# Cross-attention's row maxima: key pieces of three times 512 and one shared bank for the rests, in place of four pieces of 400

**Profile.** The page is one execution under the profiler, slowest core; times in us unless marked ns, Lnnn a source line. Parts: engine busy times, 40 slices in busy tenths (PEclk is TensorE's granted clock), DMA queues, the critical chain, the costliest instruction groups (busy, mean ns, idle before and its releaser), DMA issues. The chain is left out here.

```text
span 1039.9 us, 25944 instructions
## 1 busy us (share of the span) xinstructions
PE 934.9 (90%) x8720; PEld 463.0 (45%) x8720; DVE 829.6 (80%) x1930; ACT 595.3 (57%) x697; POOL 160.4 (15%) x231
## 2 busy tenths in 40 slices
PE   2749999999389999999999999999999997999998
PEld 1324555555123333333333333333333333888887
DVE  7945667665589999999999999999999953655554
ACT  2414444445316667777777777777777786422221
POOL 7555223333100000000000000000000002300000
PEclk9979999999659999999999999999999997899999
DMA  5361666667753223241423132413232200000000
GB/s 159 124 194 46 231 233 226 230 233 244 194 195 88 40 40 78 41 77 39 77 39 77 39 75 40 77 38 73 42 68 47 40 2 1 1 11 1 10 10 10
DMA packets 55049, 90.68 MB, mean 87 GB/s; under 512 B 8288, under 2 KB 39264, under 8 KB 54616
## 3 DMA queue, kind: packets, MB, share of 16 engines
q1 hardware_dynamic: 55000, 90.04, 33.1%
HBM read 50.46 MB, written 37.98 MB: 85 GB/s over the span
## 5 line engine op out<-in xcount | busy, mean ns | idle before, releaser
L1298 DVE TENSOR_REDUCE x_pmax<-ring 128x1 f32<-128x400 f32 (+1 forms) x1024 | 516.5, 567 | 18.7 <-PE ring L1143 10.8
L1260 ACT ACTIVATE x_probs<-S 128x1024 f32<-128x1024 f32 (+1 forms) x416 | 423.6, 1026 | 159.3 <-PE S L1187 153.7
L1143 PE MATMUL ring<-x_k,x_q 51*128 51x400 bf16 (+1 forms) x1024 | 240.1, 345 | 28.5 <-DMA x_v<-scr_v 11.0
L1163 PE MATMUL U<-x_probs,x_v 128*9 128x256 f32 (+1 forms) x3328 | 258.9, 383 | 0.5 <-ACT x_u L1251 0.3
L1187 PE MATMUL S<-x_q,x_k 54*128 54x256 bf16 (+1 forms) x1664 | 165.2, 277 | 1.0 <-ACT x_probs L1260 0.8
L1143 PEld LDWEIGHTS ring<-x_k,x_q 51*128 51x128 bf16 x1024 | 85.6, 94 | 127.5 <-DVE x_pmax L1298 89.3
L1187 PEld LDWEIGHTS S<-x_q,x_k 54*128 54x128 bf16 (+1 forms) x1664 | 49.3, 96 | 162.9 <-issue 93.0
L791 ACT ACTIVATE s_probs<-S 128x1024 f32<-128x1024 f32 x64 | 51.6, 811 | 80.1 <-PE S L731 78.9
L1508 ACT ACTIVATE e_silu<-S 128x512 f32<-128x512 f32 x64 | 38.3, 598 | 100.9 <-PE S L1443 100.9
L1274 POOL TENSOR_TENSOR x_mparts<-x_nmax,x_zero 128x8 bf16<-128x8 f32 x32 | 6.4, 200 | 533.4 <-DVE x_nmax L1302 533.4
L1163 PEld LDWEIGHTS U<-x_probs,x_v 128*9 128x9 f32 (+1 forms) x3328 | 49.7, 89 | 80.0 <-issue 77.6
(11 more groups left out here) (172 smaller groups left out, 880.5 us busy)
## 6 DMA issues: line engine op xcount, KB each, us to landing
scr_ks<-c_k SPq DMA_DIRECT2D x48, 400.2 KB, 6.6
x_k<-scr_ks SPq DMA_DIRECT2D x64, 300.2 KB
scr_v<-c_v SPq DMA_DIRECT2D x8, 936.0 KB, 7.8
x_v<-scr_v SPq DMA_DIRECT2D x32, 234.0 KB
c_ctx<-in_ctxT SPq DMA_DIRECT2D x8, 800.5 KB, 6.5
e_wd<-scr_ks_self SPq DMA_DIRECT2D x8, 384.0 KB, 4.3
x_q<-scr_qs SPq DMA_DIRECT2D x64, 48.0 KB
scr_qs_self<-x_k SPq DMA_DIRECT2D x10, 256.0 KB, 3.8
```

The source lines that it names most:

```text
L1143: pe.matmul(ring[r][:, 0:CW[c]], qb[g][rows, j, qt * P:(qt + 1) * P], kb[g][rows, j, CO[c]:CO[c] + CW[c]], start=True, stop=True)\
L1163: mm = pe.matmul(U[32 * t:32 * t + VW, 0:T], vv[g][0:m, kt, t, :], probs[0:m, (g * KT + kt) % 4, par, j * T:(j + 1) * T], start=(kt == 0), ...
L1260: act.activation(probs[0:m, u % 4, :, :], S[0:m, u % 2, :, :], ACT.Exp)\
L1298: dve.tensor_reduce(pmax[:, par, 2 * j + qt, c:c + 1], ring[r][:, 0:CW[c]], AX.X, ALU.max).then_inc(drained, 1)
```

**Timings so far.**

| what | value |
|---|---|
| time, median of 3 runs | 1042.48 us (1040.18 to 1046.12) |
| the profiled execution | 1041.73 us, span 1039.9 us |
| PE busy in the span | 934.9 us (90%) |
| DVE busy | 829.6 us (80%) |
| ACT busy | 595.3 us (57%) |
| reductions of the ring, x1024 | 516.5 us busy |
| exponentials, x416 | 423.6 us busy |
| ring matmuls, x1024 | 240.1 us busy |

**Task.**

```python
Q = split_heads(query @ wq + bq)          # 8 x 16 x 256 x 8
K = split_heads(key @ wk + bk)            # 8 x 16 x 1601 x 8
V = split_heads(value @ wv + bv)
scores = einsum('bhqd,bhkd->bhqk', Q, K) / sqrt(8)
attn = softmax(scores + log(weights + 1e-20)[:, None, None, :])
out = einsum('bhqk,bhkd->bhqd', attn, V)  # then @ wo + bo
```

**Patch.** The row pass takes three pieces of 512 keys, each a whole bank; the 65 keys left over are computed for the two heads (`j`) and two query tiles (`qt`) of one half of the partitions (`par`) into one bank, side by side, by four matmuls, and one reduction with four results takes them. A group has 24 jobs of 512 and 2 jobs of 4 x 65 at its end: 26 for 32. The schedule spreads the group's `XA` jobs over the units by the same formulas, which gives two jobs to each of the 13 units. The final reduction of `pmax` stays over four columns a row.

```diff
-XA = 2 * 2 * TT * CH
+RW = 512
+RC = S2 // RW
+RT = S2 - RC * RW
+XA = 2 * 2 * TT * RC + 2
 def cross_banks():
-    return [(j, qt, c, par) for j in range(2) for qt in range(TT) for c in range(CH) for par in range(2)]
+    return [(j, qt, c, par) for j in range(2) for qt in range(TT) for c in range(RC) for par in range(2)] + \
+           [(None, None, RC, par) for par in range(2)]
...
-        pmax = sb("pmax", [P, 2, 2 * TT, CH])
+        pmax = sb("pmax", [P, 2, 2 * TT, RC + 1])
...
                     rows = slice(HALF * par, HALF * par + KROWS)
-                    pe.matmul(ring[r][:, 0:CW[c]], qb[g][rows, j, qt * P:(qt + 1) * P],
-                              kb[g][rows, j, CO[c]:CO[c] + CW[c]], start=True, stop=True)\
-                      .then_inc(filled, 1)
+                    if c < RC:
+                        pe.matmul(ring[r][:], qb[g][rows, j, qt * P:(qt + 1) * P],
+                                  kb[g][rows, j, RW * c:RW * (c + 1)], start=True, stop=True)\
+                          .then_inc(filled, 1)
+                        return
+                    for n in range(2 * TT):
+                        j, qt = divmod(n, TT)
+                        mm = pe.matmul(ring[r][:, RT * n:RT * (n + 1)], qb[g][rows, j, qt * P:(qt + 1) * P],
+                                       kb[g][rows, j, RW * RC:S2], start=(n == 0), stop=(n == 2 * TT - 1),
+                                       skip_group_check=True)
+                    mm.then_inc(filled, 1)
...
                     dve.wait_ge(filled, use + 1)
-                    dve.tensor_reduce(pmax[:, par, 2 * j + qt, c:c + 1], ring[r][:, 0:CW[c]], AX.X,
-                                      ALU.max).then_inc(drained, 1)
+                    if c < RC:
+                        dve.tensor_reduce(pmax[:, par, TT * j + qt, c:c + 1], ring[r][:], AX.X,
+                                          ALU.max).then_inc(drained, 1)
+                    else:
+                        dve.tensor_reduce(pmax[:, par, :, c],
+                                          ring[r][:, 0:2 * TT * RT].rearrange("p (n k) -> p n k", k=RT), AX.X,
+                                          ALU.max).then_inc(drained, 1)
```

**After the run.** Faster: a run takes 2.3% less time than it did.

The changed kernel takes 1019.45 us (1018.33 to 1019.96, 4 runs) against 1043.85 us (1040.18 to 1046.12, 4 runs) of the kernel before on the same chip: ratio 0.9772, 95% interval 0.9747 to 0.9797, 24.4 us less.

A forecast was written before the change was run, and what follows sets the result against it. The prediction took VectorE's reductions to bound cross-attention: six fewer a group save 13 to 17 us, less 2 to 5 us coming back, about 11 us off, so 1031 us, with a range of 1023 to 1041 us.

The forecast's parts named there:

- VectorE as the pace: In cross-attention, VectorE's reductions set the pace: VectorE busy 194.84 of 200 us, while TensorE's 194.22 includes waiting.
- The fixed cost: On VectorE, 66 to 87 ns an instruction; six fewer save 0.40 to 0.52 us a group, 13 to 17 us.
- What comes back: In cross-attention, TensorE and VectorE nearly even, three-bank ring hides less, rests may leave VectorE dry: 2 to 5 us off.
- Two prices of TensorE: TensorE's unit in cross-attention grows from 1.08 to 1.15 us; eight small matmuls of the rests cost some 0.09 us apiece.
- the way to a slower kernel: In cross-attention, rests hold TensorE up 0.8 us a group, 26 us against 15 saved: about 1053 us; chance of slower 0.07.

**Why the direction was right and the gain twice the forecast.**

**VectorE as the pace: right.** The prediction took VectorE's reductions as what sets the pace of cross-attention. Putting six reductions a group back, with the same banks, matmuls and schedule, cost 12.5 us (1029.41 us against 1040.24 us of the kernel before, a ratio of 0.9892, where the change stands at 0.9772). That can only be if they lie on the path.

**The fixed cost: right in kind, its upper bound wrong.** It took 66 to 87 ns of fixed cost an instruction, 13 to 17 us in all. It is 64 ns (481 ns for 400 columns and 598 ns for 512, from start to start, 1.04 ns a column), 0.37 us a group with the shared bank of rests, 12 us in all. The upper bound came from reading 505 ns a reduction inside the stage as the cost of a reduction. It was 481 ns of reduction and some 20 ns of waiting for TensorE.

**What comes back: the step that failed.** The prediction said that with longer pieces TensorE and VectorE would be nearly even, that a ring of three banks would hide less, and took 2 to 5 us off for it and for the rests, which left 11 us of the 13 to 17. It had no term for waiting in the kernel before that could go away. Some waiting did come, 0.41 us a group at two places, the larger one behind the maxima; but more went, and the sum fell by 0.31 us a group, some 10 us over 31 groups. The first batch gained about 1.3 us more, about half of which differs from run to run. With the fixed cost, 11.5 us over the same 31 groups, that makes some 22 of the 23.3 us by which the stage became shorter.

**The main cause** is thus in two halves. VectorE has six reductions fewer a group, 0.37 us; and it waits 0.31 us less a group for TensorE to fill the ring. The second half stems from what a unit holds. Before, a unit with two pieces of 400 was 2 x 0.481 = 0.96 us of work for VectorE and 1.08 us for TensorE; such a unit let the ring run low, and the next unit with three pieces could not make up for it, as only three banks exist to work ahead in (four of the five reductions over 70 ns late stand at the first place behind such a unit; the part of the three banks in it is argued, not tested). After, each of the units but the last carries 2 x 0.598 = 1.20 us for VectorE, and TensorE takes 1.09 us for it when it does not wait. That TensorE's unit was what VectorE waited for is shown by shortening it in the kernel before: with the values multiplied for half of the queries (0.34 us in place of 0.55) the reductions came every 481 ns, the period fell from 17.07 to 16.46 us, and the kernel took 1019.44 us in one run, against 1043.01 us. The new split also depends on how the jobs are laid out: with 3, 1, 3, 1 jobs a unit in place of two each, 0.57 us a group of waiting came back, and the kernel took 1033.56 us. That layout parts the pairs of jobs that run side by side, so it doesn't show what evenness alone is worth.

**Two prices of TensorE were too high.** Its unit was to grow from 1.08 to 1.15 us by longer matmuls; it takes 1.09 us, as the two jobs run side by side. And the eight small matmuls of the rests were priced at some 0.09 us apiece; all eight take 0.39 us between the scores and the values of their unit. So the way to a slower kernel, rests that hold TensorE up by 0.8 us a group, didn't come about, and the last unit of a group costs no waiting.

**A price that would have hit the time for the wrong reason.** The Trainium skill's "VectorE: DVE Perf Modes", in the section on the TRN2 errata, gives a VectorE instruction that reads PSUM 120 cycles of 0.96 GHz on top of its elements. Six of those are an estimated 0.75 us a group, 24 us in all, the measured gain. But putting the six back costs half of that. The duration of one reduction carries a like term (566 ns for 400 columns, 149 ns over 400 cycles); in a row the next starts before it has ended, and 64 ns is what an instruction costs.

**Still open:** pieces of 512 and the even schedule came together. Moving the third piece of 400 behind the values, the one other order that was tried, brought nothing (ratio 0.9989, 0.9969 to 1.0009), which leans towards the length of the pieces; but its units still held two or three, and no run had pieces of 400 with an even number in each unit.

**What to carry to other kernels.**

Where instructions of an engine overlap, busy time and idle time hide small waits: compare the start-to-start interval inside the stage with the one where the engine runs alone, and take the difference for waiting, not for cost. When two engines take nearly as long as each other and share a short ring, compare their times unit by unit: here a unit that held 0.96 us of the pacing engine's work, for which the other engine took 1.08 us, lost time that the fuller units didn't give back. Fewer, longer pieces, the same number in each unit, helped at both ends; the runs don't part the two.

**What the runs showed of the hardware that was not expected.**

- A ring matmul of 512 columns on one half of the partitions takes TensorE's unit as long as a pair on both halves: 1.09 us with one job and with two. Likewise two of the four heads' value matmuls, each on its own 32 columns of the array, took 0.53 us where all four took 0.55.
- With the values shortened in the kernel before, TensorE's granted clock fell to half in the first part of the stage: 0.64 from 330 to 360 us, with TensorE busy 29.10 of 30 us, 0.50 from 360 to 390 us, with TensorE busy in all of them, and 1.00 again from 420 us on but for shorter drops, as the one that leaves 0.94 from 450 to 480 us (windows of that run):

```profile
330.00:360.00 30.00, 29.10 (x254) 9.44 (x252) 25.16 (x53) 17.89 (x19) 0.81 (x4) 0.64 0.34 66
360.00:390.00 30.00, 30.00 (x248) 9.75 (x247) 24.91 (x55) 16.77 (x17) 1.62 (x8) 0.50 0.18 37
390.00:420.00 30.00, 29.54 (x293) 10.79 (x289) 26.57 (x58) 19.80 (x20) 0.81 (x4) 0.72 0.18 35
420.00:450.00 30.00, 28.55 (x341) 11.12 (x340) 29.66 (x68) 24.34 (x26) 1.62 (x8) 1.00 0.34 68
450.00:480.00 30.00, 28.90 (x336) 11.08 (x335) 28.31 (x64) 22.89 (x25) 1.62 (x8) 0.94 0.37 68
```

Three groups between about 340 and 401 us took about 20.4 us each in place of 16.5. The runs don't show what made the clock fall.
